# The rounded half of gelu's output made on ScalarE instead of VectorE, in a top-2 expert layer

**Trace summary.** How to read it: one execution, slowest core, us unless ns; L and a number is a source line. 1 busy time by engine, 2 the same in 40 slices (tenths; PEclk the granted TensorE clock), 3 DMA queues, 4 the chain that set the end, 5 groups by cost and what they waited for, 6 DMA issues and landing times.

```text
span 478.3 us, 9402 instructions
## 1 busy us (share of the span) xinstructions
PE 318.7 (67%) x2925; PEld 262.4 (55%) x2926; DVE 311.3 (65%) x619; ACT 188.9 (40%) x356; POOL 257.6 (54%) x243
## 2 busy tenths in 40 slices
PE   2638948894895233414833576999999999993342
PEld 1623743683474101413832454989898989892331
DVE  0144777887786699997840443678787878782463
ACT  1515063425423418615420222556565656562000
POOL 5000000017775774787877777777777777775000
PEclk9755565556557555656985777999999999998555
DMA  8900020003111110221411222233332322221999
GB/s 247 289 1 0 1 68 1 0 6 107 49 40 31 50 39 24 73 69 42 130 45 57 75 63 71 88 92 89 91 94 83 92 75 88 69 81 46 238 258 264
DMA packets 50333, 39.76 MB, mean 83 GB/s; under 512 B 6447, under 2 KB 44893, under 8 KB 50315
## 3 DMA queue, kind: packets, MB, share of 16 engines
q1 hardware_dynamic: 39424, 21.77, 18.8%
q0 software_dynamic: 7488, 13.10, 8.5%
q10 hardware_dynamic: 3403, 4.68, 3.2%
HBM read 22.17 MB, written 18.27 MB: 85 GB/s over the span
## 4 chain that ended last, share of the span: by engine, by line
PE 45%; DVE 15%; issue 15%; POOL 12%; SPq 4%; DMA 4%; ACT 3%; POOLq 0%; ACTq 0%; DVEq 0%
POOL slot_rows L356 10%; PE ps L557 5%; PE ps L688 4%; SPq L331 4%; PE ps L689 4%; PE ps L690 4%; PE ps L703 4%; PE ps L702 4%; PE ps L704 4%; PE ps L571 4%; PE ps L592 3%; POOL expert_rows L384 3%; PE ps L572 3%; PE ps L677 2%; DVE acc L850 2%
## 5 line engine op out<-in xcount | busy, mean ns | idle before, releaser
L356 POOL DMA_INDIRECT slot_rows<-rows,idx x112 | 126.4, 1129 | 142.7 <-DVE idx L934 109.5
L525 ACT ACTIVATE xc<-ps,zscale 128x1024 f32<-128x1024 f32 x58 | 64.6, 1114 | 98.6 <-PE ps L690 98.6
L702 PE MATMUL ps<-w2hi,xc 128*128 x448 | 80.5, 223 | 0.0
L703 PE MATMUL ps<-w2lo,xc 128*128 x448 | 80.3, 222 | 0.0
L704 PE MATMUL ps<-w2hi,xs 128*128 x448 | 80.3, 222 | 0.0
L1047 DVE TENSOR_SCALAR xc<-xc,hscale 128x1024 f16<-128x1024 f32 x57 | 43.2, 757 | 48.6 <-PE ps L704 48.6
L1049 DVE SCALAR_TENSOR_TENSOR xs<-xc,hscale 128x1024 f16<-128x1024 f32 x57 | 73.2, 1284 | 2.0
L384 POOL DMA_INDIRECT expert_rows<-xs,acc x56 | 63.2, 1129 | 19.2 <-issue 16.5
L688 PE MATMUL ps<-xs,w1hi 128*128 128x256 f16 x232 | 66.3, 286 | 0.2 <-DVE xs L1043 0.2
L689 PE MATMUL ps<-xs,w1hi 128*128 128x256 f16 x232 | 66.1, 285 | 0.0
L690 PE MATMUL ps<-xs,w1lo 128*128 128x256 f16 x232 | 65.9, 284 | 0.0
(11 more groups left out here) (160 smaller groups left out, 602.3 us busy)
## 6 DMA issues: line engine op xcount, KB each, us to landing
acc<-slot_rows SPq DMA_DIRECT2D x45, 130.0 KB, 2.2
big<-expert_rows SPq DMA_DIRECT2D x8, 392.0 KB, 7.8
out<-x_all SPq DMA_DIRECT2D x8, 392.0 KB, 7.1
xs<-in_x SPq DMA_DIRECT2D x3, 784.0 KB, 4.6
big<-in_L_ffn_W ACTq DMA_DIRECT2D x1, 2048.0 KB, 9.9
prod<-slot_rows SPq DMA_DIRECT2D x14, 130.0 KB
slot_rows<-rows,idx POOLq DMA_INDIRECT x112, 2.3
slot_rows<-pad SPq DMA_DIRECT2D x8, 130.0 KB, 2.9
```

The source lines that it names most:

```text
L356: nc.gpsimd.indirect_dma_start(slot_dram, bass.IndirectOffsetOnAxis(idx[b][:, j, q:q + 1], 0), rows[b][:, j, q, :], None).then_inc(s_sc[b] ...
L525: nc.scalar.activation(hf[k].rearrange("p (u f) -> p u f", u=2), ps_h[k], ACT.Gelu, scale=zscale[:, 0:1]).then_inc(s_gelu, 1)
L702: nc.tensor.matmul(dst, hh, hi[c], start=(c == 0), stop=False)
L703: nc.tensor.matmul(dst, hh, lo[c], start=False, stop=False)
```

**Starting point.**

| | before |
|---|---|
| median of three runs | 480.79 us |
| the profiled execution's own time | 480.35 us |
| span of its profile | 478.3 us |
| TensorE matmul busy | 318.7 us (67%) |
| VectorE busy | 311.3 us (65%) |
| ScalarE busy | 188.9 us (40%) |
| GpSimd busy | 257.6 us (54%) |

**Computes.**

```python
x = x + conv(layernorm_over_channels(x))        # softmax-weighted taps over time, 4 heads x 5 taps
t = to_tokens(x)                                 # 6272 tokens of 128 channels
xf = layernorm(t)
w, idx = top_k(softmax(xf @ Wr), 2)              # 8 experts, two for each token
for each expert e:                               # W1[e]: 128 x 512, W2[e]: 512 x 128
    h = gelu(xf @ W1[e], approximate=False)
    acc = acc + gate[:, e] * (h @ W2[e])
t = t + acc
```

**Change tried.**

`hhi` is written by a ScalarE copy with the same scale, behind gelu of the same tile and behind the W2 product that read the buffer last. In ScalarE's loop it stands ahead of the scaling of the W2 output. VectorE's split keeps only the remainder.

```diff
@@ scalar
+            def hidden_hi(i, k):
+                act.wait_ge(s_gelu, i + 1)
+                nc.scalar.activation(hhi[k], hf[k], ACT.Copy, scale=hscale[:, 0:1]).then_inc(s_hh, 1)
+
             for i in range(2):
                 gelu(i, i)
+                hidden_hi(i, i)
             with act.Fori(0, ITERS) as it:
                 for r in range(UN):
                     i = it * UN + r
                     act.wait_ge(s_split, i + 1)
                     gelu(i + 2, r % 2)
                     act.wait_ge(s_F2, i + 3)
+                    hidden_hi(i + 2, r % 2)
                     act.wait_ge(s_ysc[r], it * (SUB * 16) + 16)
                     for u in range(SUB):
                         ins = nc.scalar.activation(ysb[r][:, u, :], ps_y[r % 2][u], ACT.Copy,
@@ vector
             def split(i, k):
-                dve.wait_ge(s_gelu, i + 1)
-                TS(hhi[k], hf[k], hscale[:, 0:1], None, ALU.mult).then_inc(s_hh, 1)
                 dve.wait_ge(s_hh, i + 1)
                 STT(out=hlo[k], in0=hf[k], scalar=hscale[:, 0:1], in1=hhi[k],
                     op0=ALU.mult, op1=ALU.subtract).then_inc(s_split, 1)
```

**Estimate beforehand.** The prediction took TensorE as the bound, with its period unchanged; about 1 us at the end and perhaps half a microsecond at loop edges made 480.8 + 1.5 = 482.3 us, range 475 to 488.

**After the run.** Slower: a run takes 1.5% more time than it did.

The changed kernel takes 486.17 us (median of 4 runs, 482.51 to 487.55) against 479.68 us before (4 runs, 473.91 to 480.95). The ratio is 1.0151, 95% interval [1.0089, 1.0214]: slower, by 4.3 to 10.3 us.

The account below looks back on a forecast made before the run.

Parts of the forecast that it names:

- The sum behind it: Whole kernel: period unchanged, about 1 us at the end, perhaps half a microsecond at loop edges: 480.8 + 1.5 = 482.3 us.
- The strongest way to slower: Steady tiles: copy and two hand-overs overrun the slack by about 0.2 us, some 49 tiles, 492 us; over 2% slower 0.12.
- TensorE is the bound and VectorE's multiply brings nothing back there: Steady stretch: TensorE busy 38.41 of 40 us, so removing VectorE's 0.75 us multiply, not itself on the path, gains nothing.
- Period unchanged: Steady tiles: period stays 2.87 us; the turned tile's copy ends at 382.99, about 0.2 us before its W1 matmuls.
- ScalarE just fits: ScalarE, steady stretch: idle 1.25 us of each 2.87, so the new copy's 1.03 us more just fits.
- About 1 us in the tail: Last tile: W2 output scaling comes 1.03 us later, hidden by GpSimd's scatters until then, adding about 1 us.
- Half a microsecond at loop edges: Loop edges: lost slack costs perhaps half a microsecond in all.

**Why the prediction was right in its range and wrong in its sum.**

The main cause: ScalarE's rounded copy comes later than VectorE's multiply did and stands ahead of the remainder, and VectorE copies the next turned tile only behind the remainder. So the chain from a W2 product over these three to a W1 product two tiles on became about 0.1 us longer than the two tiles of TensorE work it had to fit in. Eight tiles, one pass of the loop, went from 24.12 to 24.74 us. With nothing else moved, putting the copy of the turned tile ahead of the remainder gave 24.13 us (24.25 in one earlier pass) and 481.23 us, ratio to the kernel before 0.9961 [0.9905, 1.0018], where the changed kernel has 1.0151 [1.0089, 1.0214]. The same order on VectorE without ScalarE's copy gave 480.21 us and 0.9954 [0.9907, 1.0001], so the order by itself is worth nothing clear.

- **The range held, the sum did not.** The forecast was 482.3 us, 475 to 488, most likely within 2%; the kernel took 486.17 us, 1.5% more than before, with an interval that reaches 2.1%. The sum behind it, +1.5 us, was short: the measured gap is 4.3 to 10.3 us, and the time lies between the sum and the 492 us of the way to slower below.
- **TensorE is the bound and VectorE's multiply brings nothing back there: right.** VectorE's busy time fell by 43 us and the kernel got slower. With the turned tile copied first, TensorE is busy 38.34 of 40 us again, as 38.41 before, and no gain shows.
- **"Period unchanged": wrong, and this is the step that failed.** It rested on the copy of the turned tile ending 0.2 us ahead of the matmul that reads it. The copy was put at 1.03 us and measured 1.148, above even the upper bound of 1.11 that was taken from gelu; the hand-over to VectorE was put at 0.05 and measured 0.11 (381.21 + 1.15 = 382.36, remainder at 382.47); the hand-over to TensorE, 0.13 (end of the copy of the turned tile 384.09, matmul 384.22), was left out. Together that is 0.31 us against the 0.19 that was to be left. From the start of ScalarE's copy to the end of the copy of the turned tile it is 2.88 us (381.21 to 384.09) where the prediction had 2.70; with the last hand-over the W1 product comes at 3.01, and before it came 2.89 behind the multiply (380.29 to 383.18). The excess is 0.12 us, and the two steps of after, 2.90 and 2.97, sum to 0.13 more than twice 2.87.
- **The strongest way to slower was named, at the wrong size.** It was that the copy and its hand-overs overrun the slack, at 0.2 us a tile and 492 us. That happened, at 0.08 us a tile: the chain spans two tiles, so only every second W1 product comes late, by about 0.1 us, and 0.25 us more at the end of each pass of eight tiles adds the rest. Moving ScalarE's copy about 0.5 us later, behind the W2 scaling, made this plain: the steps became 2.90 and 3.48 in turn and the kernel took 494.39 us.
- **ScalarE just fits: right.** Three operations in a row on ScalarE keep to 2.87 us a tile once nothing waits on the remainder, with ScalarE busy 35.22 of 40 us. That it paces the tiles was the rival cause, and it falls by this.
- **About 1 us in the tail: right in size.** The last result scatter ends 6.1 us behind the last gelu instead of 5.2, and 5.0 behind it where ScalarE's copy stood behind the W2 scaling. The kernel before with the turned tile copied first, which has no such copy, showed 5.8 in its one profile, so how much of the 0.9 is the copy's stays open.
- **Half a microsecond at loop edges: too small.** The step across the end of a pass grew from about 3.95 to about 4.20 us, 1.3 us over the five of the steady stretch. TensorE's idle time there, put down to its own issue, went from 0.78 to 0.81 us before to 1.02 to 1.08 after, and with little to spare on the chain (four buffers of the rounded half) the step stayed at 4.09 to 4.17. That less slack leaves less of the loop's own issue hidden would fit these numbers; against it, with the turned tile copied first and 2.25 us to spare, the first two such steps still took 4.18 and 4.07 before the rest took 3.95 or 3.96. The cause stays open.

The steady tiles and the tail give 4.2 us of the profiled spans' 5.0. That is just under the lower end of the measured interval; of the rest, the traces show only scatter of about 3 us in the stage ahead of the first changed instruction.

**What to carry to other kernels.**

An operation moved to an idle engine has to fit the chain it stands in, not the idle time: add up its own duration at the new engine's speed, each hand-over, and what waits behind it in the queue of the engine that it left, up to the next instruction of the bound. Where that leaves a tenth of a microsecond, look for work that stands behind the moved one only by program order; putting the copy of the turned tile ahead of the remainder took it off the chain at no cost that these runs show.

**What the runs showed of the hardware that was not expected.**

A scaled copy of 128x1024 f32 from SBUF to f16 took ScalarE 1.148 us, more than the 1.113 of gelu on the same count from PSUM, though a 4096-column copy took 3.704 us, 0.93 a quarter: the two copies together give 0.83 ns a column and a fixed part of 0.30 us, which does not shrink with the tile. The Trainium skill, "ScalarE: Activation LUTs", section "What ACT_TABLE_LOAD costs", puts an activation with one pointer operand at 280 ns and 0.833 ns a column, by which an estimate for 1024 columns is 1.13 us; the trace agrees within 0.02. The section also has consecutive activations overlap by about 93 ns; here the W2 scaling starts at 382.27, 0.09 ahead of the end of the copy at 382.36, which agrees.

GpSimd's scatters got shorter. Before, they took 1.25 and 1.02 us in turn (timeline of GpSimd, before):

```profile
380.64 1.25 POOL L384 DMA_INDIRECT expert_rows<-sq,acc  x1 [0.30 <-issue]
382.19 1.02 POOL L384 DMA_INDIRECT expert_rows<-sq,acc  x1 [0.30 <-issue]
```

After, in the same place, each takes 0.97 us, and GpSimd idles between pairs. Some 30 us later in the same execution of after there are long ones as well:

```profile
382.01 0.97 POOL L384 DMA_INDIRECT expert_rows<-xs,acc  x1 [0.30 <-issue]
...
410.80 1.42 POOL L384 DMA_INDIRECT expert_rows<-sq,acc  x1 [0.30 <-ACT sq L544]
```

What sets the length in these traces is where a scatter starts. One that starts well inside VectorE's multiply or remainder ends 0.85 us behind the end of that operation; the others take 0.97. The first of before starts in the multiply that ends at 381.04 and ends at 381.89, the second starts in the remainder that ends at 382.36 and ends at 383.21, and the 1.42 us of after starts in a remainder that ends at 411.38 and ends at 412.22. So it is not the multiply alone; the scatters of after that start from 344 to 409 us are short because each starts outside the remainder or within 0.04 us of its end.

That fits the Trainium skill, "SBUF — State Buffer", section "Who interferes with whom", where VectorE and GpSimd take turns at one pair of ports for some of VectorE's operations: a tensor_scalar can be one, and an operation with two SBUF inputs, as the remainder is, is one against a GpSimd instruction that reads SBUF. By that section whoever comes first keeps the pair and the other waits; the remainder was not held up so here, as one that started 0.44 us into a scatter (324.13, in the one of 323.69) still took 1.29 us. Only these times were seen, not the ports. The shorter scatters brought no time, because before the change GpSimd's two scatters and their issue (1.02 + 0.30 + 1.25 + 0.30 = 2.87) already fitted into TensorE's period.
